# Graph convolution and a mixture of experts: statistics and bias fold reordered on VectorE, the split of W1 moved to ScalarE and GpSimd, W1 requested later, 48 more identity transposes on TensorE

**Profile.** The page is one execution under the profiler, slowest core; times in us unless marked ns, Lnnn a source line. Parts: engine busy times, 40 slices in busy tenths (PEclk is TensorE's granted clock), DMA queues, the critical chain, the costliest instruction groups (busy, mean ns, idle before and its releaser), DMA issues.

```text
span 498.2 us, 14583 instructions
## 1 busy us (share of the span) xinstructions
PE 476.8 (96%) x3352; PEld 396.6 (80%) x3353; DVE 419.5 (84%) x1955; ACT 341.8 (69%) x724; POOL 364.8 (73%) x407
## 2 busy tenths in 40 slices
PE   5599999999999999999999999999999999999995
PEld 4487777777777777766757999999999999999995
DVE  5989999999999999998777887777777777777773
ACT  2578988988888988888866555555555555555551
POOL 3435787888888888987767777777776566655576
PEclk9789999999999999999999999999999999999998
DMA  9449343343233233211244433333333233222111
GB/s 220 109 123 241 102 121 104 90 119 119 68 117 119 69 121 119 73 36 31 57 110 106 99 90 96 95 96 101 89 116 99 83 88 85 75 78 71 50 47 33
DMA packets 68807, 48.14 MB, mean 97 GB/s; under 512 B 8963, under 2 KB 64391, under 8 KB 68752
## 3 DMA queue, kind: packets, MB, share of 16 engines
q1 hardware_dynamic: 58832, 29.66, 23.8%
q0 software_dynamic: 8416, 17.52, 10.3%
q10 hardware_dynamic: 1504, 0.35, 0.4%
HBM read 29.35 MB, written 18.60 MB: 96 GB/s over the span
## 4 chain that ended last, share of the span: by engine, by line
PE 44%; POOL 38%; issue 13%; DVE 3%; DMA 1%; ACT 0%; POOLq 0%; DVEq 0%; SPq 0%; ACTq 0%
POOL table L464 19%; POOL pow_out L443 10%; PE ps_h L646 6%; PE ps_h L647 6%; PE ps_h L648 6%; POOL rows L448 6%; PE ps_f L660 6%; PE ps_u L660 6%; PE ps_g L660 6%; PE ps_a L660 6%; PE ps_x L635 3%; POOL out_dram L492 2%; DMA adj_in<-in_adj_dram 1%; POOL rows L455 1%; DVE bn L914 0%
## 5 line engine op out<-in xcount | busy, mean ns | idle before, releaser
L492 POOL DMA_INDIRECT out_dram<-result,token x135 | 133.9, 992 | 37.0 <-issue 32.9
L464 POOL DMA_INDIRECT table<-rows,index x128 | 131.6, 1028 | 35.2 <-issue 34.7
L817 ACT ACTIVATE hidden_q<-ps_h,b_col 128x512 f32<-128x512 f32 (+1 forms) x136 | 92.7, 682 | 87.7 <-PE ps_h L648 86.7
L774 ACT ACTIVATE hidden<-ps_h,b_col 128x512 f32<-128x512 f32 x128 | 84.8, 689 | 2.9 <-PE ps_h L565 2.9
L646 PE MATMUL ps_h<-yhat_hi,w_hi 128*128 128x512 f32 (+1 forms) x136 | 64.3, 473 | 0.3 <-ACT hidden_q L817 0.3
L443 POOL TENSOR_TENSOR pow_out<-pow_in,minus_half 128x8 f32<-128x8 f32 x32 | 53.5, 1671 | 9.9 <-DVE pow_in L1024 9.9
L563 PE MATMUL ps_h<-x2hat_hi,w_hi 128*128 128x512 f32 x128 | 59.6, 466 | 1.0 <-DVE x2hat_lo L908 0.6
L647 PE MATMUL ps_h<-yhat_lo,w_hi 128*128 128x512 f32 (+1 forms) x136 | 53.4, 393 | 0.0
L648 PE MATMUL ps_h<-yhat_hi,w_lo 128*128 128x512 f32 (+1 forms) x136 | 53.3, 392 | 0.0
L448 POOL TENSOR_TENSOR rows<-pow_in,minus_half 128x4 f32<-128x4 f32 x32 | 33.5, 1048 | 26.8 <-DVE pow_in L1024 26.7
L565 PE MATMUL ps_h<-x2hat_hi,w_lo 128*128 128x512 f32 x128 | 50.5, 395 | 0.0
(11 more groups left out here) (145 smaller groups left out, 1176.9 us busy)
## 6 DMA issues: line engine op xcount, KB each, us to landing
rows_b<-table SPq DMA_DIRECT2D x135, 69.5 KB
x_in<-in_x_dram SPq DMA_DIRECT2D x32, 256.0 KB, 3.1
adj_in<-in_adj_dram SPq DMA_DIRECT2D x32, 256.0 KB, 3.5
out_dram<-result,token POOLq DMA_INDIRECT x135, 2.3
wd_sb<-in_L_ffn_Wd_dram SPq DMA_DIRECT2D x4, 512.0 KB, 8.1
table<-rows,index POOLq DMA_INDIRECT x128, 2.5
table<-filler SPq DMA_DIRECT2D x9, 69.5 KB
bd_all<-in_L_ffn_bd_dram SPq DMA_DIRECT2D x1, 512.0 KB, 6.0
```

Source lines behind the costliest of these rows:

```text
L464: pool.indirect_dma_start(table, bass.IndirectOffsetOnAxis(ap=index[:, n % UR, t:t + 1], axis=0), rows[:, n % UR, t], None).then_inc(scatt ...
L492: pool.indirect_dma_start(out_rows, bass.IndirectOffsetOnAxis(ap=token[:, q.slot, t:t + 1], axis=0), result[:, q.slot, t], None, bounds_ch ...
L774: act.activation(hidden[:, c], ps_h[c % 2][:], ACT.Gelu, bias=b1_col[:, c:c + 1]).then_inc(h_sb, 1)
L817: act.activation(hidden_q[:, q.slot2, c, q.cols], ps_h[c % 2][:, q.cols], ACT.Gelu, bias=b1_col[:, c:c + 1]).then_inc(bh_sb, 1)
```

**Timings so far.**

| | us |
|---|---|
| median of 3 runs (lowest, highest) | 499.97 (498.69, 501.38) |
| the profiled execution, its own time | 499.95 |
| its span in the profile | 498.2 |
| TensorE busy | 476.8 (96%) |
| VectorE busy | 419.5 (84%) |
| GpSimd busy | 364.8 (73%) |
| ScalarE busy | 341.8 (69%) |

**Task.**

```python
# x, adj: (128, 128, 128)
h = layernorm(x)                                  # over the features, eps 1e-5
d = sum(adj, -1) ** -0.5                          # 0 where infinite
x = x + relu((adj * d[:, :, None] * d[:, None, :]) @ (h @ W.T + b))
z = layernorm(x)
H = gelu(z @ W1 + b1)                             # W1 (128, 512)
p = softmax(H @ Wg + bg)                          # Wg (512, 8)
e = argmax(p)                                     # one expert for each token
x = x + p[e] * (H @ Wd[e] + bd[e])                # Wd (8, 512, 128)
```

**Patch.** On VectorE, x's statistics of group 0 come first, then the fold of the bias, then the degrees of group 0; before, the degrees came first and the fold after the moments. The split of W1 leaves VectorE: ScalarE copies the high part and GpSimd subtracts the low part, both in round 0. ScalarE requests W1 after its first copy of an adjacency instead of third in its program. TensorE makes 16 more identity transposes in round 0 before `linear`, 12 more in round 0 and 20 more in round 1 before the transposes of x2hat. Their results are not read.

```diff
@@ gpsimd
                 if c == 0:
                     pool.wait_ge(ffn_in, 16 * 4)
                     pool.tensor_copy(wg_sb[:, :, 0:E], wg_in[:]).then_inc(const_pool, 1)
+                    pool.wait_ge(w1_split, 1)
+                    pool.tensor_tensor(w1_lo[:], w1_sb[:], w1_hi[:].bitcast(F32), ALU.subtract).then_inc(w1_split, 1)
@@ tensor, hidden_chunk
                     if g.fixed and g.n == 0:
-                        pe.wait_ge(const_dve, 2)
+                        pe.wait_ge(w1_split, 2)
@@ tensor, body
                 if isinstance(k, int) and c == 0:
                     fold_transpose()
+                if isinstance(k, int) and c == 0:
+                    warm(16)
                 if cur:
                     linear(cur)
...
                 if three:
                     ranks(three)
+                if isinstance(k, int) and 0 <= c < 2:
+                    warm(12 + 8 * c)
                 if one:
                     x2_transposes(one)
@@ scalar
             act.dma_start(gnn_b_col[:], gnn_b.rearrange("(f a) -> f a", a=1)).then_inc(gnn_in, 16)
-            act.dma_start(w1_sb[:], w1).then_inc(ffn_in, 16)
             act.dma_start(b1_col[:], b1.rearrange("(c p) -> p c", p=P), allow_slow_non_contiguous=True
...
                 if nxt and not two:
                     adj_copy(nxt)
+                if isinstance(k, int) and c == A_FIRST:
+                    act.dma_start(w1_sb[:], w1).then_inc(ffn_in, 16)
...
                 if isinstance(k, int) and c == 0:
                     fold_copy()
+                    act.wait_ge(ffn_in, 16 * 4)
+                    act.copy(w1_hi[:], w1_sb[:]).then_inc(w1_split, 1)
                 if cur:
                     relu(cur)
@@ vector
-            def split_w1():
-
-                dve.wait_ge(ffn_in, 16 * 4)
-                dve.tensor_copy(w1_hi[:], w1_sb[:]).then_inc(const_dve, 1)
-                dve.wait_ge(const_dve, 1)
-                dve.tensor_tensor(w1_lo[:], w1_sb[:], w1_hi[:].bitcast(F32), ALU.subtract).then_inc(const_dve, 1)
...
                 if c == A_FIRST - 1:
+                    x_statistics(far)
+                    fold_gnn_b()
                     degrees(far)
-                    x_statistics(far)
                 statistics(far, nxt, one, two, four, c + 2)
...
-                if c == A_FIRST - 1:
-                    fold_gnn_b()
...
-                if c == 0:
-                    split_w1()
```

More of the change, by code:

```diff
@@ L221, in moe_gnn_kernel @@
         const_pool = sem("const_pool")
-        const_dve = sem("const_dve")
+        w1_split = sem("w1_split")
         wt_ps = sem("wt_ps")
```

**Effect.**

| | before | after |
|---|---|---|
| median (lowest, highest), 9 runs each | 499.97 us (498.69, 501.38) | 498.08 us (497.72, 498.59) |
| the profiled execution, its own time | 499.95 us | 497.99 us |
| its span | 498.2 us | 496.3 us |

A forecast was written before the change was run, and what follows sets the result against it. VectorE's in-order program was taken to pace the first 30 us, TensorE the rest from about 26 us. Order and landing 1.2, split 1.1 and clock 0.6 us sum to about 2.9 of 499.97 us: 497.1 us, range 495.2 to 499.5.

The forecast's parts named there:

- faster by over 0.5%: Whole kernel: time falls by more than 0.5%, chance 0.55, against 0.39 for within 0.5% and 0.06 for slower.
- the change acts only on the first 30 us: Start of the kernel: only the first 30 us change; the rest of the span shifts by as much.
- VectorE paces the first rounds and TensorE the rest, so an earlier start carries through: VectorE's in-order program sets the early pace; from about 26 us TensorE is never idle for long, so early gains shift the rest.
- The new order starts the first power about 0.7 us earlier: Kernel start: statistics and fold fill VectorE's 2.30 us wait for adjacency 0; GpSimd's first power, at 8.27 us, moves 0.7 earlier.
- Without W1 beside it the adjacency lands half a microsecond earlier; together 1.2 us: First transfers: without W1 sharing them, the adjacency lands perhaps half a microsecond earlier; with the new order, 1.2 us.
- The split leaves VectorE: 1.1 us: Where VectorE was busy 3.86 of 4 us: removing W1's split saves 1.1 us; ScalarE and GpSimd have idle time.
- The clock is worth 0.6 us: TensorE at 18 to 22 and 26 to 30 us: transposes fill earlier idle time, stages run twice as fast; 0.6 us counted.
- The strongest way to the other side: First rounds: x 0 lands after adjacency 0, late W1 holds ScalarE before group 0's relu, transposes delay `linear`; 502 us.

**Why the prediction was right in direction and too large.**

The kernel became 1.7 us faster (ratio 0.9966, interval 0.9955 to 0.9977); forecast were 2.9 us, and 497.1 us against a measured 498.08. The outcome given the better chance, faster by over 0.5%, did not come in. Two marks serve as clocks below: the start of GpSimd's power for group 5 (the sixth power), at 36.94 us before and 35.81 us after, and the start of VectorE's sum of agg and x for group 31 (the last sum of phase A), at 248.36 and 246.60 us.

The main cause of the gain is that the first rounds finish 1.13 us earlier, for two reasons. The 48 identity transposes keep TensorE's clock at 1.00, which is worth 0.70 us by the sixth power. And with W1 requested later x 0 is there early enough for x's statistics and the bias fold to fill VectorE's wait for the first adjacency: new order and later request together are worth 0.44 us. The other 0.63 us of the 1.76 us at the last sum come from later rounds, in which no instruction was changed. The prediction said that the change acts only on the first 30 us and had no term for them. That the total came as near to 2.9 us as it did is in this part luck.

The main cause of the shortfall is that the third part, W1's split off VectorE, brought nothing in the first rounds: GpSimd's subtraction holds VectorE for 0.97 us. The second is that order and landing, put at 1.2 us, brought 0.44.

The parts add up along one chain of kernels. The kernel before starts its sixth power at 36.94 us; with the transposes alone at 36.24; with the new order and the later W1 too, and the split still on VectorE, at 35.80; with the split moved as well, the whole change, at 35.81. At the last sum of phase A the same chain reads 248.36, 247.59, 247.02 and 246.60 us, and the ratios are 0.9991, 0.9980 and 0.9966. Each mark is from one execution, and the landing of the second adjacency alone moves the marks by up to 0.3 us; the intervals of neighbouring ratios overlap.

Point by point:

- *VectorE paces the first rounds and TensorE the rest, so an earlier start carries through.* That it carries through is right: with GpSimd's subtraction left out, group 1's sum started 1.22 us earlier than in the changed kernel and group 31's 1.31 us. That TensorE paces the rest of phase A is not shown, and some rounds speak against it. From 60 to 100 us VectorE is busy 39.73 of 40 us in the kernel before, with TensorE's 39.98, and a gap of 0.26 us in VectorE's program, at 57.88 us, goes with a round longer by 0.35 us.
- *The new order starts the first power about 0.7 us earlier.* It was 0.50 us. Of that 0.35 us is left at the second power, as VectorE then waits 0.83 us for the second adjacency. Filling one wait for data moved VectorE into the next one, which I had not looked for. In three other kernels with the same start of VectorE's program the second adjacency came 0.08 to 0.26 us sooner, so the lead is 0.35 to 0.6 us. This term was mis-sized.
- *Without W1 beside it the adjacency lands half a microsecond earlier; together 1.2 us.* The sum failed. The adjacency does come earlier, but by less: with VectorE's old order and W1 requested late it was in use at 5.49 us, against 5.65 before. And in the new order this brings nothing more, since VectorE gets to the first degrees only at 5.80 us, behind the fold: the two gains do not add. What the later request does for the new order is to bring x early. With W1 requested early again and all else changed, x 0 was in use at 5.19 us instead of 4.26, and the first power started at 8.70 us, 0.93 us later and 0.43 us later than before the change. The two parts that I added up at 1.2 us measured 0.44 us together at the sixth power.
- *The split leaves VectorE: 1.1 us.* This step failed. Adding up busy times said that GpSimd had room; it had, but its subtraction runs against VectorE. VectorE's `scale`, a product of 4 elements per partition, took 1.13 us instead of 0.16, and with the split put back on VectorE alone the kernel reached the sixth power at 35.80 us, the changed kernel at 35.81. With the subtraction left out, the stretch between the sums of groups 0 and 1 shrank from 6.64 to 5.62 us and the kernel took 496.87 us. By the ratio the move of the split was still worth about 0.7 us over the whole kernel (0.9980 against 0.9966, intervals that overlap). 0.42 us of it is in the traces, all from later rounds. With the split on VectorE, one round is 0.36 us longer, with a gap of 0.26 us in VectorE's program whose cause is open. Another is 0.63 us longer: a scatter on GpSimd meets VectorE's sum, takes 1.63 us instead of 1.03, and VectorE then waits 0.67 us for GpSimd. Two rounds are 0.3 us shorter each. The first two differences are the same in all three kernels with the split on VectorE and absent in all five without, so they go with VectorE's program; how is not shown.
- *The clock is worth 0.6 us.* Right in size when alone: 0.70 us by the marks, 0.45 us by the ratio. Within the whole change it is worth more: without the transposes the changed kernel took 499.03 us and its sixth power started at 37.09 us, 1.28 us later. There VectorE, by then 1.6 us ahead of the kernel before, waited 0.58 us for a relu behind the slow TensorE, and then ran into GpSimd's subtraction.
- *The strongest way to the other side.* It did not come. x 0 was there at 4.26 us, before the adjacency; even with W1 requested early it came first, in use at 5.19 us while TensorE waited for the adjacency until 6.07 us, though so late that the new order lost time. Nor did the other parts show: ScalarE copied the high part of W1 at 14.84 us, ahead of the relu at 16.25, and `linear` started at 15.09 us against 15.44 before.

The hold is the one that the Trainium skill describes, in "SBUF — State Buffer", section "Who interferes with whom": a VectorE instruction with two SBUF inputs contends with a GpSimd instruction that reads SBUF. By that page's section "SBUF: two separate sides", the one that starts first keeps the shared port pair for the whole instruction. The traces agree: `scale` has two SBUF inputs and ended 0.02 us after GpSimd's subtraction, and in the other direction GpSimd's copy of the gate weights took 0.41 us beside VectorE's sum, and 0.21 us where no such instruction ran at its start. That the port is the mechanism is the page's word; the runs show the hold.

**What to carry to other kernels.**

- Work moved from VectorE to GpSimd is not gone because GpSimd was idle: look at what VectorE runs in those same microseconds, and put such a piece where VectorE runs nothing that GpSimd can hold, or give it to another engine (the subtraction on ScalarE was not tried). Here 1.10 us of VectorE's work became 0.97 us of waiting.
- A reorder that fills a wait for data depends on which transfer lands first. Read the landing of both, and of the next one, and change the requests and the order together.
- Two gains by the same wait do not add: an earlier landing is worth nothing behind work that was moved in front of it.
- Fillers that hold TensorE's clock are worth what the other engines wait for TensorE, and this grows when the other engines are made earlier.

**What the runs showed of the hardware.**

- Without the 48 identity transposes TensorE's granted clock fell from 1.00 to 0.50. In the kernel before, TensorE had been idle from 13.34 to 15.44 us and again from 16.57 to 18.22 us, and the drop came between 17 and 18 us; in the changed kernel without its transposes it had been idle from 12.73 to 14.82 us, and the drop came between 14 and 15 us. With them the clock stayed at 1.00, although TensorE was nearly idle between 23 and 24.4 us.
- Of 37 scatters issued by GpSimd between 112 and 195 us in the kernel before, 25 take 0.95 or 0.96 us, 3 take 1.17 or 1.18 us, and 9 take 1.62 or 1.63 us. These 9 start 0.02 or 0.03 us before VectorE's 0.69 us sum, which has two SBUF inputs. Where one started 0.60 us before the sum, in the changed kernel, it took 1.03 us.
- With the transfer of 256 KB of W1 asked for at 1.73 us on ScalarE's queue, x 0 was first used at 5.19 us instead of 4.26, though it had been asked for on SyncE's queue 0.93 us before W1 (at 0.80 us).
